# Loading the looked-up tables row-contiguous per partition, and splitting them from a PSUM copy

## What was changed

Each table is loaded with eight consecutive rows on one partition (125 partitions of 4 KB) by one DMA instead of two, and the row numbers for the compare follow that order. ScalarE, after rounding a piece, copies its two halves into the two PSUM banks that later hold the products, and VectorE subtracts from there, half by half. A staging buffer is free once it is copied. The memsets of staging buffers and of PSUM are gone, the first table is loaded ahead of the wide ids, two compares stand ahead of the first split, and the first products wait for the last split.

```diff
-            load_tile(0, 0)
-            for t in range(BUFS):
-                load_ids_wide(0, t)
-            load_tile(0, 1)
-            for t in range(BUFS, SLOTS):
-                load_ids_wide(0, t)
-            sp.wait_ge(stage_zero, len(stage))
+            load_idx(0, 0)
             for n, (kind, x) in enumerate(PIECES):
                 if piece_before(n) is not None:
-                    sp.wait_ge(piece_lo, piece_before(n) + 1)
+                    sp.wait_ge(piece_raw, 2 * piece_before(n) + 2)
                 if kind == "table":
-                    full, rows = ROWS[x] // P, tables[TABLED[x]]
-                    view = to.rearrange("p (c d) -> p c d", d=P)
-                    sp.dma_start(view[:, 0:full, :], rows[0:full * P, :].rearrange("(c p) d -> p c d", p=P)
+                    sp.dma_start(to[0:KP, :], tables[TABLED[x]].rearrange("(p c) d -> p (c d)", c=TC)
                                  ).then_inc(loaded, 16)
-                    if ROWS[x] > full * P:
-                        sp.dma_start(view[0:ROWS[x] - full * P, full, :], rows[full * P:ROWS[x], :]
-                                     ).then_inc(loaded, 16)
...
+                if n == 0:
+                    for t in range(BUFS):
+                        load_ids_wide(0, t)
+                elif n == 1:
+                    load_dense(0, 0)
+                    load_tile(0, 1)
+                elif n == 2:
+                    for t in range(BUFS, SLOTS):
+                        load_ids_wide(0, t)
...
+        def half_piece(e):
+            return slice(e * STAGE // 2, (e + 1) * STAGE // 2)
+        def raw_half(e):
+            return zps[e][:, :, :].rearrange("p g m -> p (g m)")
...
-            nc.gpsimd.iota(row_of_int[:], pattern=[[P, TC]], base=0, channel_multiplier=1)
+            nc.gpsimd.iota(row_of_int[:], pattern=[[1, TC]], base=0, channel_multiplier=TC)
...
             def piece_to_lo(n):
                 hi, lo = piece_split(*PIECES[n])
                 dve.wait_ge(piece_hi, n + 1)
-                nc.vector.tensor_tensor(lo, stage[STAGE_OF[n]], hi.bitcast(F32), ALU.subtract).then_inc(piece_lo, 1)
+                rows = piece_rows(n)
+                for e in range(2):
+                    dve.wait_ge(piece_raw, 2 * n + e + 1)
+                    nc.vector.tensor_tensor(lo[0:rows, half_piece(e)], raw_half(e)[0:rows],
+                                            hi[0:rows, half_piece(e)].bitcast(F32), ALU.subtract).then_inc(piece_lo, 1)
...
-            for e in range(2):
-                nc.vector.memset(zps[e][HALF // 2:HALF, :, :], 0.0).then_inc(zps_zero, 1)
-            for piece in stage:
-                nc.vector.memset(piece[:, min(ROWS) // P * P:], 0.0).then_inc(stage_zero, 1)
...
-            for t in range(BUFS):
-                make_onehot(0, t)
-                piece_to_lo(t)
+            make_onehot(0, 0)
+            make_onehot(0, 1)
+            piece_to_lo(0)
+            make_onehot(0, 2)
+            piece_to_lo(1)
+            piece_to_lo(2)
...
             def piece_to_hi(n):
                 act.wait_ge(stage_loaded[STAGE_OF[n]], piece_loaded(n))
-                nc.scalar.copy(piece_split(*PIECES[n])[0], stage[STAGE_OF[n]]).then_inc(piece_hi, 1)
+                rows = piece_rows(n)
+                raw = stage[STAGE_OF[n]][0:rows]
+                nc.scalar.copy(piece_split(*PIECES[n])[0][0:rows], raw).then_inc(piece_hi, 1)
+                for e in range(2):
+                    if n > 0:
+                        act.wait_ge(piece_lo, 2 * n + e - 1)
+                    nc.scalar.copy(raw_half(e)[0:rows], raw[:, half_piece(e)]).then_inc(piece_raw, 1)
...
             def products(i, k, u):
                 if not (isinstance(i, int) and i == 0 and nth == 0):
                     pe.wait_ge(z_taken[e], ZU * i + nth)
+                else:
+                    pe.wait_ge(piece_lo, 2 * len(PIECES))
```

More of the change, by code:

```diff
@@ L76, in dlrm_tower @@
     TC = STAGE // P
-    ROWS = [tables[f].shape[0] for f in TABLED]
+    KP = tables[TABLED[0]].shape[0] // TC
+    assert all(tables[f].shape[0] == KP * TC for f in TABLED)
     SLOTS = NT // 2
@@ L176, in dlrm_tower @@
         consts_made = sem("consts_made")
-        zps_zero = sem("zps_zero")
-        stage_zero = sem("stage_zero")
         stage_loaded = [sem(f"stage_loaded{h}") for h in range(len(stage))]
         piece_hi = sem("piece_hi")
+        piece_raw = sem("piece_raw")
         piece_lo = sem("piece_lo")
@@ L259, in _, with load_idx, load_dense @@
         def _(sp):
-            def load_tile(i, k):
[L261 to L265, removed]
+            def load_idx(i, k):
+                sp.dma_start(idx[:, k, :], ids_t[bass.ds(TILES * i + k, 1), :, :].rearrange("a p f -> p (a f)")
+                             ).then_inc(idx_ready[k], 16)
+            def load_dense(i, k):
+                sp.dma_start(emb[:, k, 0, :], dense_t[bass.ds(TILES * i + k, 1), :, :].rearrange("a p d -> p (a d)")
+                             ).then_inc(dense_ready[k], 16)
+            def load_tile(i, k):
+                load_idx(i, k)
+                load_dense(i, k)
             def load_ids_wide(i, t):
@@ L301, in _ @@
                                  ).then_inc(loaded, 16)
-                if len(stage) <= n < len(stage) + NT - SLOTS:
+                if n == 0:
[7 more added lines that the diff above has]
+                        load_ids_wide(0, t)
+                elif len(stage) <= n < len(stage) + NT - SLOTS:
                     load_ids_wide(0, n - len(stage) + SLOTS)
@@ L364, in _, with piece_rows @@
             sp.wait_ge(pool_read, 16 * POOL_READS)
-        def piece_dmas(kind, x):
-            return 2 if kind == "table" and ROWS[x] % P else 1
         def piece_loaded(n):
-            return 16 * sum(piece_dmas(*PIECES[x]) for x in range(n + 1) if STAGE_OF[x] == STAGE_OF[n])
+            return 16 * sum(1 for x in range(n + 1) if STAGE_OF[x] == STAGE_OF[n])
+        def half_piece(e):
+            return slice(e * STAGE // 2, (e + 1) * STAGE // 2)
+        def raw_half(e):
+            return zps[e][:, :, :].rearrange("p g m -> p (g m)")
+        def piece_rows(n):
+            return KP if PIECES[n][0] == "table" else P
         def piece_split(kind, x):
@@ L395, in _ @@
             nc.gpsimd.memset(ident[:], 0.0).then_inc(consts_zero, 1)
-            nc.gpsimd.iota(row_of_int[:], pattern=[[P, TC]], base=0, channel_multiplier=1).then_inc(consts_made, 1)
+            nc.gpsimd.iota(row_of_int[:], pattern=[[1, TC]], base=0, channel_multiplier=TC).then_inc(consts_made, 1)
             pool.wait_ge(consts_zero, 1)
@@ L482, in one_pass @@
                         piece_to_lo(n)
-                    dve.wait_ge(piece_lo, len(PIECES))
+                    dve.wait_ge(piece_raw, 2 * len(PIECES))
                     nc.vector.memset(zs[:, 0, :], 1.0).then_inc(bias_step, 1)
@@ L675, in look_up @@
                 if i_is(i, 0):
-                    pe.wait_ge(piece_lo, t + 1)
+                    pe.wait_ge(piece_lo, 2 * t + 2)
                 for c in range(TC):
-                    kk = min(P, ROWS[t] - c * P)
                     for h in range(2):
-                        last = nc.tensor.matmul(ps[:, 0:NS], table[0:kk, t, h, c, :], onehot[0:kk, t % BUFS, c, :],
+                        last = nc.tensor.matmul(ps[:, 0:NS], table[0:KP, t, h, c, :], onehot[0:KP, t % BUFS, c, :],
                                                 start=(c == 0 and h == 0), stop=(c == TC - 1 and h == 1))
@@ L787, in _ @@
             pe.wait_ge(consts_made, 2)
-            pe.wait_ge(zps_zero, 2)
             one_pass(0, mlp=False, last=False)
```

## The program it belongs to

```python
e = jnp.stack([tbl_f[ids[:, f]] for f in range(26)], axis=1)
T = jnp.concatenate([dense[:, None, :], e], axis=1)        # 2048 x 27 x 128
Z = jnp.einsum('bnd,bmd->bnm', T, T)
z = Z[:, iu0, iu1]                                         # upper triangle, 351
h = jnp.concatenate([z, dense], axis=1)
h = jnp.maximum(h @ W_top1 + b_top1, 0.0)                  # 479 -> 512
h = jnp.maximum(h @ W_top2 + b_top2, 0.0)                  # 512 -> 256
y = h @ W_top3
```

## Baseline

| | |
|---|---|
| Time, median of 3 runs | 389.63 us (387.07 to 392.48) |
| Profiled execution: its own time / its span | 387.44 us / 385.6 us |
| Busy PE, DVE, ACT, POOL | 332.4, 236.8, 152.5, 257.1 us |
| Chain that ended last, by engine | PE 72%, POOL 11%, DMA 5%, issue 5%, ACT 4% |
| POOL gathers, 256 | 252.7 us busy, 987 ns each; 84.1 us idle before them |
| DVE one-hot compares, 80 | 179.7 us busy, 2281 ns each |
| ACT copies of 128x512 out of PSUM, 80 | 44.7 us busy, 642 ns each |

### Profiler output for the unedited kernel

One profiled execution on the slowest core, in us unless ns is written; L12 is line 12 of the kernel. 1 busy time (PEld: TensorE's weight loads), 2 busy tenths in 40 slices (PEclk: granted clock), 3 DMA queues, 4 the chain that ended last, 5 costly groups with the idle time before them and its releaser, 6 DMA issues.

```text
span 385.6 us, 10690 instructions
## 1 busy us (share of the span) xinstructions
PE 332.4 (86%) x4208; PEld 317.0 (82%) x4208; DVE 236.8 (61%) x173; ACT 152.5 (40%) x254; POOL 257.1 (67%) x269
## 2 busy tenths in 40 slices
PE   0178659499999999999999999999999999998665
PEld 0177558399989998999899998999899989988564
DVE  4299967278736964597449771986369735941110
ACT  1176543234245424534443425442454245344212
POOL 5788887777777777777777776777677767701200
PEclk9999998889999999999999999999999999999969
DMA  2999645546347652567246624666265627501300
GB/s 73 247 276 259 208 101 92 179 100 116 86 77 207 126 108 59 174 154 99 79 145 177 98 89 95 186 125 102 66 201 129 113 60 166 147 22 48 105 2 0
DMA packets 50015, 47.22 MB, mean 122 GB/s; under 512 B 21100, under 2 KB 43908, under 8 KB 49998
## 3 DMA queue, kind: packets, MB, share of 16 engines
q1 hardware_dynamic: 41598, 29.89, 34.3%
q0 software_dynamic: 8384, 17.09, 16.2%
q10 hardware_dynamic: 16, 0.01, 0.0%
HBM read 38.09 MB, written 8.86 MB: 122 GB/s over the span
## 4 chain that ended last, share of the span: by engine, by line
PE 72%; POOL 11%; DMA 5%; issue 5%; ACT 4%; SPq 2%; DVE 1%; POOLq 0%
PE ring L680 35%; PE zps L692 14%; POOL emb L390 11%; PE ring L669 7%; PE ring L698 6%; PE ring L699 5%; PE ring L700 5%; DMA emb<-tbl,idx 3%; ACT xt L537 2%; DMA bounce<-zb 1%; SPq L234 1%; DMA idx<-ids 1%; SPq L242 1%; DMA zs<-bounce 0%; ACT xt L548 0%
## 5 line engine op out<-in xcount | busy, mean ns | idle before, releaser
L390 POOL DMA_INDIRECT emb<-tbl,idx x256 | 252.7, 987 | 84.1 <-issue 75.9
L439 DVE TENSOR_TENSOR onehot<-ids_wide,row_of 128x2048 fp32r<-128x2048 int32 x80 | 179.7, 2281 | 41.4 <-PE ring L680 38.0
L680 PE MATMUL ring<-onehot,table 128*128 128x256 f32 (+1 forms) x1280 | 164.2, 289 | 25.6 <-DVE table L473 19.2
L680 PEld LDWEIGHTS ring<-onehot,table 128*128 128x128 f32 (+1 forms) x1280 | 159.4, 196 | 27.3 <-issue 20.2
L548 ACT COPY xt<-ring 128x256 f32<-128x256 f32 x80 | 55.1, 688 | 86.6 <-PE ring L680 86.4
L692 PEld LDWEIGHTS zps<-xt 128*54 128x54 f32 x2048 | 55.2, 132 | 11.3 <-issue 5.9
L692 PE MATMUL zps<-xt 128*54 128x54 f32 x2048 | 58.6, 217 | 5.3 <-ACT xt L537 3.7
L537 ACT COPY xt<-ring 128x512 f32<-128x512 f32 (+1 forms) x80 | 44.7, 642 | 10.4 <-PE ring L669 10.1
L425 DVE COPY zb<-zps 118x432 f32<-118x432 f32 x32 | 19.3, 603 | 46.6 <-PE zps L692 46.6
L669 PE MATMUL ring<-ident,emb 128*128 128x128 f32 x272 | 36.6, 278 | 10.0 <-DMA emb<-tbl,idx 9.7
L698 PE MATMUL ring<-zs_hi,w_hi 117*128 117x256 f32 (+2 forms) x128 | 38.2, 298 | 5.5 <-DVE zs_lo L467 4.8
(11 more groups left out here) (34 smaller groups left out, 135.8 us busy)
## 6 DMA issues: line engine op xcount, KB each, us to landing
ids_wide<-ids_rows SPq DMA_DIRECT2D x80, 128.0 KB
bounce<-zb SPq DMA_DIRECT2D x32, 182.2 KB
emb<-tbl,idx POOLq DMA_INDIRECT x256
zb<-tbl SPq DMA_DIRECT2D x7, 448.0 KB
bounce<-zb SPq DMA_DIRECT2D x30, 87.8 KB
zs<-bounce SPq DMA_DIRECT2D x84, 27.0 KB
zs<-tbl SPq DMA_DIRECT2D x3, 448.0 KB
emb<-dense SPq DMA_DIRECT2D x16, 64.0 KB
```

Of the source, the lines that this page charges most:

```text
L390: pool.indirect_dma_start(emb[:, k, x, :], None, tables[f], bass.IndirectOffsetOnAxis(ap=idx[:, k, f:f + 1].bitcast(U32), axis=0),).then_i ...
L439: nc.vector.tensor_tensor(onehot[:, t % BUFS, :, :], ids_wide[:, t % SLOTS, :].unsqueeze(1).to_broadcast([P, TC, NS]), row_of[:].unsqueeze ...
L680: last = nc.tensor.matmul(ps[:, 0:NS], table[0:kk, t, h, c, :], onehot[0:kk, t % BUFS, c, :], start=(c == 0 and h == 0), stop=(c == TC - 1 ...
```

## A guess before measuring

The prediction took pass 0's GpSimd gathers as the chain, then TensorE, which only shifts; products starting earlier gain 8.5 us, gathers allow 9.5, and it took 9: 380.6 us, range 377 to 386.

## Measured

The kernel now needs 2.2% more time.

The changed kernel takes 397.76 us (median, 396.71 to 399.77) beside 389.45 us for the kernel before on the same chips: a ratio of 1.0215, interval 1.0131 to 1.0299. So it is slower, and the interval leaves open whether by more than 2%. The profiled execution took 398.53 us, its span is 396.5 us.

The account below looks back on a forecast made before the run.

Parts of the forecast that it names:

- The gathers lose 9.5 us to the subtract from SBUF, and a subtract from PSUM gives them back: Pass 0: VectorE's SBUF subtracts stretch GpSimd gathers, losing 9.5 us by the 32nd; reading PSUM should remove the stretch.
- The chain then moves up with GpSimd, which never pauses in this stretch: After pass 0's gathers: products of 56.51 us and the pass 1 gather issued at 70.82 us both move up with GpSimd.
- VectorE keeps up, starting near 7 us and ending near 48, so the products start near 48: Pass 0: ten compares (22.8 us) and thirteen splits (17 us) make 40 us; products start near 48 instead of 56.51 us.
- It would end slower, at about 398 us, if the two PSUM halves serialized copy and subtract: Hand-over in pass 0: some 2.5 us more per piece, last split near 65 us, kernel about 398 us; slower given 0.06.

## Review

### Why the prediction was wrong

The main cause of the measured loss is the table load over 125 partitions. It drives the DMA engines at little more than half of what they can do here, 170 GB/s at a share of 0.53 between 14 and 40 us against 277 GB/s at 1.01 before, so a table lands only every 5.3 us while VectorE could take one every 3.4 us. With this load alone put into the kernel before, it took 401.96 us; with this load alone undone in the changed kernel, it took 380.72 us.

What in the 125 makes it slow: not the 4 KB runs, and not that it is a single DMA (two halves of 2 KB each over the same 125 partitions: 397.65 us). What is left is the number of partitions. With each table cut into 112 and 13 of them the kernel takes 383.11 us, into 50 and 75 380.71 us, into 61 and 64 458.83 us (one run each for the last two). The kept traces list every DMA packet, and they show how many table packets of 4 KB are under way at once. In the 20 us that begin 15 us after the first table packet it is mostly five in the changed kernel (53% of the time, and more than five in 5%), mostly one with 61 and 64 (74%), and anything up to 16 with 112 and 13. Each DMA also adds some packets of 4 bytes: per table, a second DMA of 125 partitions adds 5, and 112 and 13 together make 24 more than the 125 alone, 50 and 75 make 20 more, 61 and 64 make 12 more.

The Trainium skill, "DMA: Bandwidth & Descriptors", section "Why a DMA increments its semaphore by 16 and not by 1", says that a DMA runs on the largest number of engines up to 16 that divides the slowest dimension of both sides. By it 125 runs on 5 engines, 61 on 1, 50 on 10, 75 on 15, 13 on 13, and 112 and 64 on 16. The traces agree: with one packet of 4 bytes for each engine, 16 + 13 - 5 is 24, 10 + 15 - 5 is 20, and 1 + 16 - 5 is 12. The pace agrees roughly: at 19 KB per us an engine with 125 partitions, an estimate for the 61 on one engine is 13 us a table, and 11.4 were measured. The traces name no engine, so that a packet under way, or one of 4 bytes, stands for one engine is a reading, though all these counts fit it.

Point by point:

- The gathers lose 9.5 us to the subtract from SBUF, and a subtract from PSUM gives them back: right. The 32nd gather started at 42.28 us instead of 51.73, and from the third on each took 0.94 or 0.95 us. The slow load alone would also have removed most of the stretch; but with the old load and the subtract from PSUM the 32nd gather started at 42.36 us, and gathers that started under such a subtract kept their 0.94 us (one at 27.38 us, 0.33 us into it). So there the subtract from PSUM did it.
- The chain then moves up with GpSimd, which never pauses in this stretch: wrong. GpSimd came to wait 21.24 us for the ids of pass 1, which the sync engine issues behind the last load of pass 0. Even with the old load in place it waited 3.67 us, since GpSimd was early and the ids were not.
- VectorE keeps up, starting near 7 us and ending near 48, so the products start near 48: this is the step that failed. The sum had VectorE's work (thirteen splits of about 1.3 us, measured 1.28 to 1.29) and ScalarE's, and took for granted that the tables land in time. The load had no term. Its edit was in the diff, 128 partitions turned into 125, and the profile before showed the DMA engines full in just this stretch, with tables rounded as they landed 2.0 to 2.2 us apart; over 125 partitions it was 5.3 us. In the changed kernel the last split ended at 71.7 us and the products started at 71.8. With the old load the last split ended at 54.0 us, still 6 us late, with idle time where a load or ScalarE was behind.
- It would end slower, at about 398 us, if the two PSUM halves serialized copy and subtract: the number was met by chance and the mechanism was not. With the halves kept and each table loaded in two DMAs over 50 and 75 partitions, the kernel took 380.71 us. Nor does that sum come out: 2.5 us more for each of twelve pieces, on top of 48 us, put the last split at 78 us and not at 65.

The forecast of 380.6 us is what the change gives without its new load (380.72 us), but part of that is luck. The gain was 8.0 us beside its kernel before of 388.71 us, where 9 were forecast. The products were to start at 48 us and started at 54.18. That did not matter, since the next gather of pass 1, not the products, held TensorE at 70.36 us, if only by 0.20 us; and GpSimd, which was to gain 9.5 us, was 6.0 us earlier in pass 1. How much of the gain is due to the split from PSUM and how much to the new order of the loads was not tried apart, so it stays open.

### What to carry to other kernels

When a diff changes the shape of a DMA, give the load a term of its own: bytes over the rate that this shape can reach, and look first at the number of partitions. Cut an awkward count into two that have large divisors up to 16 (125 into 50 and 75, or 112 and 13; not into 61 and 64). And when a wait names an engine, follow that engine one step back before blaming it: here VectorE waited for ScalarE's new copies, and ScalarE for a load.

### What the runs showed of the hardware

A gather on GpSimd was stretched by a VectorE subtract with both operands in SBUF only where it started while the subtract ran; then, with one exception, it ended about as much later as the subtract still had to go. Gathers and then subtracts of the kernel before with the new load alone:

```profile
29.28 0.95 POOL L386 DMA_INDIRECT emb<-tbl,idx  x1 [0.30 <-issue]
...
34.28 1.55 POOL L386 DMA_INDIRECT emb<-tbl,idx  x1 [0.30 <-issue]
...
38.64 0.95 POOL L386 DMA_INDIRECT emb<-tbl,idx  x1 [0.30 <-issue]
```

```profile
29.38 1.22 DVE L470 TENSOR_TENSOR table<-zb,table 125x1024 fp32r<-125x1024 f32 x1 [1.52 <-ACT table L588]
33.79 1.23 DVE L470 TENSOR_TENSOR table<-zb,table 125x1024 fp32r<-125x1024 f32 x1 [3.19 <-ACT table L588]
...
38.61 1.28 DVE L470 TENSOR_TENSOR table<-zs,table 125x1024 fp32r<-125x1024 f32 x1 [1.40 <-ACT table L588]
```

The gather of 29.28 us was there 0.10 us ahead of the subtract and took its 0.95 us. The one of 34.28 us came 0.49 us after, with 0.74 us of the subtract left, and took 0.61 us longer than 0.94. The exception is the one of 38.64 us: it started only 0.03 us after a subtract and took 0.95 us, while the subtract took 1.28 us instead of 1.22 to 1.23. In the kernel before, the gather of 20.51 us met 1.16 us of a subtract and took 1.03 us longer. So what the stretch costs depends on where the starts fall, and a slower table load by itself removed most of it.

The Trainium skill, "SBUF — State Buffer", section "SBUF: two separate sides", describes the port pair that VectorE and GpSimd share as an exclusive lock, for a VectorE instruction with two SBUF inputs against a GpSimd one that reads SBUF: who starts first has it for the whole instruction, and the other is blocked. The trace agrees for the gathers that start second, but for the one of 38.64 us. For a subtract that starts second it does not show a block: the one of 29.38 us took 1.22 us and started 0.04 us after the rounding that released it, and four others that started 0.22 to 0.76 us behind a gather took 1.22 or 1.23 us.

An awkward number of partitions costs more the fewer packets it leaves under way at once: 61 and 64 instead of 50 and 75 brought the time from 380.71 to 458.83 us, with tables 11.4 us apart instead of 3.7. With 61 and 64 it was one table packet for 74% of the 20 us counted above, with 125 five for 53%.
